# Two attentions that score every pair twice, in both orders, with the position bias of the second one added by TensorE

## The edit

Scores are no longer turned. They are computed twice. The first pass (`score`) has queries on partitions and serves only for the row maximum (`score_max`); the negated maxima are turned, split into two parts and written by DMA into two extra rows of the query stack (`turn_max`, `max_high`, `max_low`, `load_max`), where the key stack holds ones. The second pass (`score_turned`) has keys on partitions and so comes out already turned and with the maximum subtracted; ScalarE takes the exponential of it straight from PSUM. q and k are split into two float32r parts in place of three bfloat16 ones, and the stack has 48 rows (50 with the maxima); two heads lie on rows 0 and 64. A tick is two heads and 128 queries (or keys): 32 ticks for a batch element.

In attention a the mask is added on TensorE by an identity matmul in bfloat16. In attention b the maximum still needs the bias table (VectorE, 128x512, the sum goes back to PSUM), and the second pass gets the bias from TensorE: four matmuls in 32-column groups pick shifted copies of the bias, split into three bfloat16 parts (`hankel`). `weigh` takes up to 512 queries in one matmul instead of 128. The scoring runs half a batch element ahead of the second pass, and the residual goes through DRAM instead of waiting in SBUF.

```diff
-Q_PARTS = (0, 0, 1, 1, 0, 2)
-K_PARTS = (0, 1, 0, 1, 2, 0)
+SROWS = 3 * DH
+Q_SLOTS = (0, 0, 1)
+K_SLOTS = (0, 1, 0)
...
-        q_stack = [sb(f"q_stack{t}", [KROWS, HT, L], BF16) for t in range(DT)]
+        q_stack = [sb(f"q_stack{t}", [P, HT // 2, L], F32R) for t in range(DT)]
+        s_ps = [ps(f"s_ps{i}", [P, 2, L]) for i in range(2)]
+        st_ps = ps("st_ps", [P, 2, L])
...
+            def load_max(p, t, g):
+                sp.wait_ge(m_low, at(p, 4, 2 * t + g + 1))
+                for f in range(2):
+                    for part in range(2):
+                        row = 64 * f + SROWS + part
+                        sp.dma_start(q_stack[t][row:row + 1, 2 * g:2 * g + 2, :].bitcast(FP32),
+                                     m_parts[HT * f:HT * (f + 1), part, :].bitcast(FP32))\
+                            .then_inc(m_loaded[t][g], 16)
...
-            def shift(b, n):
...
+            def score_max(b, s):
...
+                if rotary:
+                    dve.tensor_reduce(out=top[:, g, :].rearrange("p (f c) -> p f c", f=2)[:, :, col],
+                                      in_=s_ps[s % 2][:, :, 0:keys_of(qt)], op=ALU.max, axis=AX.X)\
+                        .then_inc(max_done, 1)
+                else:
+                    dve.sem_inc(gate, 1)
+                    for f in range(2):
+                        ins = dve.tensor_tensor_reduce(
+                            out=s_ps[s % 2][:, f, :], in0=s_ps[s % 2][:, f, :],
+                            in1=table[:, HT * t + 2 * hp + f, P * qt:P * qt + L], scale=1.0, scalar=-3.0e38,
+                            op0=ALU.add, op1=ALU.max, accum_out=top[:, g, HT * f + col:HT * f + col + 1])
+                    ins.then_inc(max_done, 1)
...
+            def exps(b, s, f):
...
+                act.wait_ge(st_done, n + 1)
+                act.activation(probs[:, ko % 2, 2 * pr + f, first:L], st_ps[:, f, first:L], ACT.Exp,
+                               scale=SCALE if rotary else 1.0).then_inc(exp_done, 1)
...
-            def turn(b, n):
...
+            def score(b, s):
+                p, t, hp, qt, n = score_unit(b, s)
+                keys = keys_of(qt)
...
+                since(pe, max_done, n - 1)
+                for f in range(2):
+                    rows = slice(64 * f, 64 * f + SROWS)
+                    ins = pe.matmul(s_ps[s % 2][:, f, 0:keys], q_stack[t][rows, hp, qt * P:(qt + 1) * P],
+                                    k_stack[t][rows, hp, 0:keys], start=True, stop=True, skip_group_check=True)
+                if rotary:
+                    for f in range(2):
+                        ins = pe.matmul(s_ps[s % 2][:, f, keys - P:keys], ident16[:, :], mask_qk[:, :],
+                                        start=False, stop=True, skip_group_check=True)
+                ins.then_inc(s_done, 1)
+
+            def score_turned(b, s, f):
...
+                since(pe, exp_done, n - 1)
+                ins = pe.matmul(st_ps[:, f, first:L], k_stack[t][rows, hp, kt * P:(kt + 1) * P],
+                                q_stack[t][rows, hp, first:L], start=True, stop=True, skip_group_check=True)
+                if rotary:
+                    ins = pe.matmul(st_ps[:, f, first:first + P], ident16[:, :], mask_kq[:, :],
+                                    start=False, stop=True, skip_group_check=True)
+                else:
...
+                    for a in range(NT):
+                        ins = pe.matmul(st_ps[VW * a:VW * (a + 1), f, :], pick[:, :],
+                                        hankel[:, HT * t + 2 * hp + f, VW * a + P * kt:VW * a + P * kt + L],
+                                        start=False, stop=True, tile_position=(0, VW * a), skip_group_check=True)
+                ins.then_inc(st_done, 1)
+
+            def weigh(p, t, g, ko):
...
+                for j in range(G):
+                    ins = pe.matmul(o_ps[VW * j:VW * (j + 1), first:L], values[:, kt, HT * t + G * g + j, :],
+                                    probs[:, ko % 2, j, first:L], start=(ko == 0), stop=True,
+                                    tile_position=(0, VW * j), skip_group_check=True)
+                ins.then_inc(pv_done, 1)
...
+            def body(b):
+                for s in range(TICKS):
...
+                    if ok(b):
+                        score_turned(b, s, 0)
+                    if ok(score_unit(b, s)[0]):
+                        score(b, s)
+                    if ok(b):
+                        score_turned(b, s, 1)
+                    unit = weigh_unit(b, s)
+                    if unit and ok(unit[0]):
+                        weigh(*unit)
```

More of the change, by code:

```diff
@@ L79 @@
 UNTIE = 1.0 - 2.0 ** -23
+F32R = mybir.dt.float32r
+TICKS = 32
+FAR = -1e30
+PREP_TICK = 5
+CONST_TICK = 28
+SROWS = 3 * DH
+HANK = 3 * VW + 3 * P + L
+NI = 4
+Q_SLOTS = (0, 0, 1)
+K_SLOTS = (0, 1, 0)
+KT_ORDER = (0, 3, 1, 2)
+QT_ORDER = (0, 1, 3, 2)
+PV_LAG = 3
+STATS_TICK = {True: (3, 10), False: (4,)}
+APPLY_TICK = {True: (9, 16), False: (15,)}
+ROPE_LAG = 4
+HIGH_LAG = {True: 7, False: 1}
+JOBS = ((1, "turn_max", (0, 1), 0),
+        (3, "turn_o", (1, 1), -1),
+        (5, "turn_heads", 0, -1),
+        (6, "turn_heads", 1, -1),
+        (8, "out", 0, -1),
+        (9, "turn_max", (1, 0), 0),
+        (10, "out", 1, -1),
+        (11, "turn_o", (0, 0), 0),
+        (12, "item", 2, 1),
+        (15, "item", 3, 1),
+        (17, "turn_max", (1, 1), 0),
+        (18, "value", 0, 1),
+        (19, "turn_o", (0, 1), 0),
+        (20, "value", 1, 1),
+        (22, "turn_z", 0, 2),
+        (24, "turn_z", 1, 2),
+        (25, "turn_max", (0, 0), 1),
+        (26, "item", 0, 2),
+        (27, "turn_o", (1, 0), 0),
+        (29, "item", 1, 2))
 def at(index, per, n):
@@ L237, in attention @@
+        k_stack = [sb(f"k_stack{t}", [P, HT // 2, L], F32R) for t in range(DT)]
         values = sb("values", [P, NT, H, VW])
[L238 to L245, removed]
+        late_values = sb("late_values", [P, NT, HT, DH])
+        top = sb("top", [P, 2, 2 * HT])
@@ L289, in attention, with keys_of, first_of @@
         item_copied = item_biased if rotary else qk_ready
-        BIAS, SWAP, SIN, HIGH, MID = (0, 1, 4, 6, 9) if rotary else (0, None, None, 1, 4)
-        items = [("q", 0), ("k", 0), ("q", 1), ("k", 1)]
-        NI = len(items)
+        n_set = 11 if rotary else 7 + NPART
         n_const = 16 * (len(w) + len(vecs) + (4 if rotary else 2))
[L297 to L310, removed]
+        def keys_of(qt):
+            return P * (qt + 1) if rotary else L
+        def first_of(kt):
+            return P * kt if rotary else 0
         def since(eng, sem, value):
@@ L339, in bodies, with ok, only, score_unit @@
-        def bodies(eng, body):
[L340 to L344, removed]
+        def ok(p):
+            return not isinstance(p, int) or 0 <= p < B
+        def only(b, n):
+            return isinstance(b, int) and b == n
+        def score_unit(b, s):
+            p, t = (b, 1) if s < TICKS // 2 else (b + 1, 0)
+            u = s % (TICKS // 2)
+            return p, t, u // NT, QT_ORDER[u % NT], at(p, TICKS, (TICKS // 2) * t + u)
@@ new lines, in weigh_unit, with norm_steps @@
+        def weigh_unit(b, s):
+            s -= PV_LAG
+            p, r = (b, s) if s >= 0 else (b - 1, s + TICKS)
+            return (p, r // 16, r % 16 // 8, r % 8 // 2) if r % 2 == 0 else None
+        def norm_steps(b, s):
+            steps = []
+            for k in range(norms):
+                for t in range(NT):
+                    if s == STATS_TICK[rotary][k] + t:
+                        steps.append(("stats", k, t))
+                    if s == APPLY_TICK[rotary][k] + t:
+                        steps.append(("apply", k, t))
+            return steps if ok(b + 2) else []
@@ new lines, in item_steps @@
+        def item_steps(b, s, lag):
+            found = []
+            for tick, kind, args, off in JOBS:
+                if kind == "item" and tick + lag in (s, s + TICKS):
+                    p = b + off if tick + lag == s else b - 1 + off
+                    if ok(p):
+                        found.append((p, args))
+            return found
+        def bodies(eng, body):
+            for b in (-2, -1, 0):
+                body(b)
+            with eng.Fori(1, B - 2) as b:
+                body(b)
+            for b in (B - 2, B - 1, B):
+                body(b)
@@ new lines, in body @@
+            def body(b):
+                if ok(b):
+                    load_stack(b, 1, 1, at(b, 64, 0))
+                if ok(b + 2) and not only(b, -2):
+                    load_x(b + 2)
+                if ok(b - 1):
+                    since(sp, x_stored, at(b - 1, 16, 0))
+                    sp.sem_inc(dma_gate, 1)
+                    sp.wait_ge(res_saved, at(b - 1, 16, 16))
+                    sp.sem_inc(dma_gate, 1)
+                    if not rotary:
+                        sp.wait_ge(zt_copied, min(b + 2, B) * DT if isinstance(b, int) else at(b, DT, 2 * DT))
```

(168 more changed lines are left out.)

673 lines of the change are left out of this document (212 added, 461 removed).

## The computation

```python
x = x + attn_a(layernorm(x))     # attn_a: its own layer norm and residual, rope on q and k,
                                 # causal mask, scores = q k^T / 4
x = x + ffn(layernorm(x))        # blockwise FP4 quantisation and dequantisation, gate, up, down
x = x + attn_b(layernorm(x))     # scores = q k^T / 4 + pos_bias[head, i - j + 511], no mask
x = x + ffn(layernorm(x))

# inside each attention
probs = softmax(scores, axis=-1)
out = probs @ v
out = heads_side_by_side(out) @ Wo + bo
```

## The kernel as it stood

| | |
|---|---|
| median of three runs | 4169.54 us (4162.54 to 4170.56) |
| the profiled execution's own time | 4169.01 us |
| its span | 4167.2 us |
| TensorE (PE) busy | 3675.3 us, 88% |
| VectorE (DVE) busy | 3466.4 us, 83% |
| ScalarE (ACT) busy | 2109.2 us, 51% |
| GpSimd (POOL) busy | 1038.6 us, 25% |
| TensorE clock granted, mean | 0.951 |
| moved by DMA | 268.62 MB, 64 GB/s on average |

### Its profile

How to read it: one execution, slowest core, us unless ns; L and a number is a source line. 1 busy time by engine, 2 the same in 40 slices (tenths; PEclk the granted TensorE clock), 3 DMA queues, 4 the chain that set the end, 5 groups by cost and what they waited for, 6 DMA issues and landing times. The chain is left out here.

```text
span 4167.2 us, 98560 instructions
## 1 busy us (share of the span) xinstructions
PE 3675.3 (88%) x29218; PEld 2442.3 (59%) x29218; DVE 3466.4 (83%) x9674; ACT 2109.2 (51%) x4487; POOL 1038.6 (25%) x889
## 2 busy tenths in 40 slices
PE   4888888889887889888599999999999997988898
PEld 2555555555554666666366666666666665666666
DVE  7888888888886899998488888888887886999997
ACT  3555666656564223232366666666666664232222
POOL 3333333333331222322211111111111110222222
PEclk9999999999998999999799999999999998999999
DMA  4454354354342111111533333333333320111111
GB/s 97 84 104 80 74 101 89 76 106 82 74 95 46 30 43 40 38 38 38 144 66 71 72 70 58 58 62 57 71 72 69 69 52 21 38 38 41 40 40 35
DMA packets 268210, 268.62 MB, mean 64 GB/s; under 512 B 23760, under 2 KB 257104, under 8 KB 267856
## 3 DMA queue, kind: packets, MB, share of 16 engines
q1 hardware_dynamic: 257616, 247.62, 28.4%
q10 hardware_dynamic: 10240, 16.79, 1.6%
HBM read 163.65 MB, written 83.89 MB: 59 GB/s over the span
## 5 line engine op out<-in xcount | busy, mean ns | idle before, releaser
L597 DVE CUSTOM_DVE_ANT_0 b_biased<-b_s_ps,b_table 128x512 f32<-128x512 f32 x1024 | 693.2, 685 | 196.4 <-PE b_s_ps L851 185.7
L745 ACT ACTIVATE b_probs<-b_t_ps 128x512 f32<-128x512 f32 x1024 | 609.5, 595 | 429.5 <-PE b_t_ps L861 429.4
L861 PE MATMUL b_t_ps<-b_flip,b_shifted 128*128 128x128 f32 x4096 | 635.6, 278 | 0.7 <-DVE b_shifted L608 0.4
L861 PEld LDWEIGHTS b_t_ps<-b_flip,b_shifted 128*128 128x128 f32 x4096 | 527.8, 144 | 118.0 <-DVE b_shifted L608 13.9
L597 DVE CUSTOM_DVE_ANT_0 a_biased<-a_s_ps,a_table 128x128 f32<-128x128 f32 (+3 forms) x1024 | 487.6, 486 | 110.4 <-PE a_s_ps L851 38.1
L745 ACT ACTIVATE a_probs<-a_t_ps 128x128 f32<-128x128 f32 (+3 forms) x1024 | 441.0, 435 | 251.8 <-PE a_t_ps L861 230.9
L861 PE MATMUL a_t_ps<-ident,a_shifted 128*128 128x128 f32 x2560 | 472.0, 283 | 106.3 <-DVE a_shifted L608 100.8
L851 PE MATMUL b_s_ps<-b_k_stack,b_q_stack 96*128 96x512 bf16 x1024 | 404.5, 396 | 78.3 <-issue 53.3
L608 DVE TENSOR_SCALAR b_shifted<-b_biased,b_top 128x512 f32<-128x512 f32 x768 | 434.2, 565 | 0.0
L861 PEld LDWEIGHTS a_t_ps<-ident,a_shifted 128*128 128x128 f32 x2560 | 298.1, 143 | 230.7 <-DVE a_shifted L608 123.3
L1348 PE MATMUL f_down<-wd_t,f_h_t 128*128 128x256 f32 x1536 | 405.2, 420 | 6.9 <-DVE f_x_out L1222 5.2
(11 more groups left out here) (161 smaller groups left out, 6032.8 us busy)
## 6 DMA issues: line engine op xcount, KB each, us to landing
qk_parts<-a_parts SPq DMA_DIRECT2D x64, 384.0 KB, 2.6
a_q_stack<-qk_parts SPq DMA_DIRECT2D x192, 128.0 KB, 4.5
a_k_stack<-qk_parts SPq DMA_DIRECT2D x192, 128.0 KB, 4.4
qk_parts<-b_parts SPq DMA_DIRECT2D x64, 384.0 KB, 2.5
b_q_stack<-qk_parts SPq DMA_DIRECT2D x192, 128.0 KB, 4.4
b_k_stack<-qk_parts SPq DMA_DIRECT2D x192, 128.0 KB, 4.6
a_swapped<-a_plain ACTq DMA_DIRECT2D x128, 128.0 KB, 2.1
a_x_in<-in_x SPq DMA_DIRECT2D x16, 512.0 KB, 5.0
```

The costliest lines, as they stand in the source:

```text
L597: dve.tensor_tensor_reduce(out=biased[:, n % RING, 0:keys], in0=s_ps[n % RING][:, 0:keys], in1=table[:, 0 if rotary else head, first:first ...
L745: act.activation(probs[:, u % 2, m % G, 0:keys // P, :], t_ps[m % 2][:, 0:keys].rearrange("p (k q) -> p k q", q=P), ACT.Exp, scale=-1.0 if ...
L861: ins = pe.transpose(t_ps[m % 2][:, k * P:(k + 1) * P], shifted[:, m % RING, k * P:(k + 1) * P], (ident if rotary else flip)[:, :])
```

## Timing with the edit

Slower: a run takes 21.2% more time than it did.

The changed kernel took 5047.31 us (5033.47 to 5078.02) against 4170.05 us: a ratio of 1.2118, 95% interval 1.206 to 1.2175. It is slower by 877 us.

A forecast was written before the change was run, and what follows sets the result against it. TensorE was taken to bound attention b and be nearly level with VectorE in a. Savings of 130 us in b and 220 in a, less perhaps 20 per stage for filling, gave about 310: 3840 us, between 3540 and 4130.

The forecast's parts named there:

- The step that failed first: Attention b: each 512-column second score or group of four bias matmuls takes 0.23 to 0.3 us, 30 to 38 us given back.
- The other side of that sum: Attention b: removing the turn saves TensorE 604 us in the window, 40 us a batch element.
- overfill the window together: Attention b: turns, scores and weighing together exceed the window, so most of a 395 ns score's end overlaps its neighbours.
- The second step: Attention a: a batch element falls from roughly 80 us to about 66, with narrow tiles and no bias.
- no bias: Attention a: narrow tiles and no bias were the grounds given for about 66 us a batch element.
- VectorE did drop: Both attentions: without shift and with plain maxima, VectorE drops to about 60 us an element in b, 45 in a.
- the 47 ns a record: Attention b: the weighing's 47 ns for each 128-column record suggests that four column groups run side by side.
- The weighing got cheaper: Attention b: fewer, wider weighing matmuls, together with paired first scores, save some 6 us more a batch element.
- DMA had room: Both attentions: DMA moves more, but has room at 34 to 46%.
- The named way to the slower side: Attention b: float32r or bias groups run slower, 115 us an element, about 4350 us in all; no chance given.

## Afterwards

### Why the prediction was wrong

The prediction was 3840 us, faster by about 330; the kernel took 5047 us, slower by 877.

**The main cause.** The change replaces TensorE's transposes, four in a row of one tile shape, with many short phases of float32r and bfloat16 matmuls in changing tile shapes. At most steps from one such phase to the next a gap of 0.1 to 0.2 us (at 2.4 GHz) is left in which no column streams, and the masks and bias groups between the scores also keep scores on different halves of the rows from running side by side. A tick of attention a (256- and 512-column scores) took 2.37 us at 1.2 GHz; without its mask matmuls it took 0.94 us at the same clock. In attention a, where the phases are narrow, TensorE was also granted 1.2 GHz for most of the stage. Of the 1207 us between the forecast and the measured time about 880 lie in attention a (it went from 1327 to 2009 us, mean granted clock 0.97 to 0.68; the forecast had it at about 1130) and about 300 in attention b (from 1513 to 1707, forecast about 1400). With the scores read from a bfloat16 tile, in the same order and number, the whole kernel took 4451 us, 596 less; without the mask matmuls alone 4471 us; with both edits 4187 us, within 0.5% of the kernel before. Alone the two gave attention a 399 and 558 us, together 667, less than their sum; with both, TensorE waited for exponentials in 130 of 900 us.

**The step that failed first: 0.23 to 0.3 us for a 512-column phase, float32r as fast as bfloat16.** In attention b the five score and bias phases of a tick measured 0.43, 0.33, 0.34, 0.32 and 0.33 us, 1.75 us in all where the forecast had, with the pair of first scores counted once, 1.15 to 1.5. The columns are as fast as assumed. What was left out is the gap before them: about 0.1 us at each change of tile shape, which bfloat16 keeps too (0.33 us from the bias group to the pair), and another 0.1 us where the float32r weight load shows (0.43 against 0.32 us, 0.34 against 0.23). The load itself takes 183 to 193 ns for 50 rows and 128 columns against 94 ns in bfloat16. The Trainium skill, TensorE: Matmul & The Clock Gate, section "Weight-path perf modes", says that the fast weight load is used for 128 weights that are not FP32; the trace agrees, if float32r counts as FP32 there: the bfloat16 loads of 128 columns are recorded as four runs of 32 and take as long as a load of 32 columns (93 ns), the float32r ones as one run of 128. The Trainium skill, TensorEngine Tiling (Array Packing), section "Key Properties", says that a change of tiling mode drains TensorE; the trace agrees, with 0.33 us between different shapes and 0.23 between equal ones. So attention b came to 101 us a batch element instead of 83.

The other side of that sum was too large as well. The removed transposes were put at 40 us a batch element from their busy time, 604 us. But the busy times of TensorE's groups in that window of 1390 us add up to 1702 us, since they overlap, and counted from each start to the next, without waits, the transposes held TensorE for 513 us, 34 a batch element. The second scores and bias groups, counted so, took 45 where 30 to 38 were forecast. (The transposes, scores and weighing, which the forecast said overfill the window together, are 1357 of its 1390 us.)

**The second step: attention a at 66 us a batch element, at the full clock.** No sum was given for it. It took 121 us from 300 to 1800 us. The prediction took the clock of the kernel before for granted. A tick of the same widths took 1.50 us at 2.4 GHz and 2.37 us at 1.2. A mean of 0.68 between the levels 0.5 and 1 puts 64% of 2009 us, 1286 us, at the lower one; by those two ticks that time would be 814 us at the upper one, so the clock is worth about 470 us, an estimate, of the 682 lost, and the gaps and waits about 210. (Wide matmuls lose more by the clock than such a tick: four projection matmuls of 512 columns took 3.78 us against 1.94. So 470 is rather low.) The clock does not fall only after waits. Near 1012 us it fell at the end of a wait of 2.83 us for an exponential; but near 1036 us it fell after ordinary ticks without any wait in the trace:

```profile
1034.00:1036.00 2.00, 2.00 (x12) 0.91 0.09 35
1036.00:1038.00 2.00, 2.00 (x8) 0.50 0.00 0
```

(2 us windows of the changed kernel, TensorE only: length, busy and instructions, granted clock, DMA share, GB/s.) "Busy 89%" in attention a was thus no sign of a well used engine.

**The masks were not priced.** The forecast for attention a said "no bias" and gave nothing for the mask matmuls, which are four of 128 columns a tick. Before a phase of another tile shape they take 0.16 us each in the second pass and 0.21 for the pair in the first at 2.4 GHz, 0.22 and 0.32 at 1.2; a third to two thirds of that is gap. And they stand between scores that would otherwise run side by side. Taking them out gave 558 us.

**What was right.** VectorE did drop (1207 to 864 us in attention b, 1108 to 691 in a; 54 and 43 us a batch element where 60 and 45 were forecast, though the figures behind the 60 give 48: 492 us in a window of 600 are 75 an element, less 27 for the shift). The 32-column groups run side by side, which the 47 ns a record that the forecast gave as a sign, against 53 ns for 128 columns at 2.4 GHz, hardly showed. The weighing got cheaper (24 to 17 us a batch element in b), and DMA had room. None of it mattered, since TensorE was the bound in both attentions. The named way to the slower side, that float32r or the bias groups run slower, pointed at one of the causes, but for attention b, which came to 101 us an element where that case had 115; it did not see attention a. And with both costs gone attention a still took 1342 us, 84 an element, since TensorE then waited for ScalarE: the 66 of the forecast was too low without them too.

**What stays open.** How much of the float32r cost in attention a is the gap itself and how much the clock was not measured apart; about 150 of 399 us are gap by the distances, an estimate. That the gaps bring the lower clock fits some runs (0.68 as changed, 0.75 without masks, 0.81 with bfloat16 scores) but is not shown: 0.75 also came with wider masks and as many gaps, and with both causes gone the clock was 0.79, lower than with bfloat16 scores alone. TensorE then waited more, which may be why. The bfloat16 scores were constants, so a part of the data in the clock is not excluded either. Removing the bias matmuls from attention b, which was expected to lower its clock, raised it in the steady part from 0.93 to 0.96.

### What to carry to other kernels

Count TensorE's work in phases, not only in columns: here a group of matmuls that differed from its neighbour in tile shape cost about 0.1 us on top of its columns, and a float32r phase whose weight load was not hidden another 0.1, so that a 128-column phase at 2.4 GHz was mostly gap. Keep matmuls that can share the array next to each other: without the masks between them the scores of a tick took 0.94 us instead of 2.37 with the masks. Read what a removed group is worth from the distances between starts, not from its busy time (513 against 604 us for the transposes). When a change makes an engine's work shorter and more broken, read the granted clock of that stage before relying on durations taken at the old one. And work removed from an engine that is level with the bound buys nothing if even a little is added to the bound.

### What the runs showed of the hardware that was not expected

TensorE can be recorded as busy 89% of a stage, with few waits, and yet be granted 1.2 GHz for most of it (0.68 on average, single windows of 2 us at 0.50 one after the other; from 300 to 1800 us it was idle for 120 of 1500). Float32r matmuls of 50 rows stream a column a cycle like bfloat16 (at 2.4 GHz 256 more columns took 0.11 us more, 0.32 to 0.43); the difference is in the weight load, 183 to 193 ns against 94. Two matmuls of 48 rows, on rows 0 and 64, ran side by side: 0.34 us for two of 512 columns, 0.23 in bfloat16. Without the mask or bias matmuls between them, so did scores of different passes: the second score on one half and the first score on the other started 0.01 us apart, although the first score on the same half stands between them in the program. That one started 0.38 us (attention a at 1.2 GHz) and 0.34 us (attention b at 2.4 GHz) later.
